# Attention beside projection: one unit every 67 steps instead of every 64

**Profiler page.** One profiled execution on the slowest core, in us unless ns is written; L12 is line 12 of the kernel. 1 busy time (PEld: TensorE's weight loads), 2 busy tenths in 40 slices (PEclk: granted clock), 3 DMA queues, 4 the chain that ended last, 5 costly groups with the idle time before them and its releaser, 6 DMA issues.

```text
span 2667.6 us, 54732 instructions; the slowest of 8 cores (2662.9 to 2667.6 us)
## 1 busy us (share of the span) xinstructions
PE 2370.4 (89%) x19764; PEld 1167.0 (44%) x19764; DVE 1460.2 (55%) x2797; ACT 1599.4 (60%) x1708; POOL 295.8 (11%) x375
## 2 busy tenths in 40 slices
PE   4899999999999999777667499998898888999998
PEld 2455555555554555443223244444343334444443
DVE  4555554355566533105777656665666665555552
ACT  3699999999999999994444322222223333444441
POOL 2000000000000000000000033332333330000000
PEclk9899999999999999998988699999999999999999
DMA  6211111033356300102333134443533334554441
GB/s 159 64 45 45 37 21 32 11 90 109 90 144 155 96 14 2 33 2 100 122 127 125 69 119 138 139 138 103 184 121 119 116 110 142 164 172 139 142 143 56
DMA packets 130072, 262.61 MB, mean 98 GB/s; under 512 B 41361, under 2 KB 74129, under 8 KB 129682
## 3 DMA queue, kind: packets, MB, share of 16 engines
q1 hardware_dynamic: 127362, 244.43, 28.0%
q0 software_dynamic: 2448, 14.68, 3.3%
HBM read 198.26 MB, written 75.50 MB: 103 GB/s over the span
## 4 chain that ended last, share of the span: by engine, by line
PE 67%; DVE 14%; ACT 10%; issue 6%; DMA 1%; DVEq 1%; ACTq 0%; POOL 0%; POOLq 0%; SPq 0%
PE p L805 17%; PE pwx L769 13%; PE acc L595 9%; PE sc L562 9%; ACT ptil L1376 7%; PE pf L510 6%; PE pcx L784 5%; PE pf L514 3%; DVE bnbuf L1101 2%; ACT hsb L1482 2%; DVE x2t L1119 2%; DVE bnbuf L1102 1%; ACT qx L1452 1%; DVE stat L1130 1%; DVE mincc L1227 1%
## 5 line engine op out<-in xcount | busy, mean ns | idle before, releaser
L1376 ACT ACTIVATE ptil<-sc,negM 128x1024 bf16<-128x1024 f32 x1024 | 1069.3, 1130 | 43.0 <-PE sc L564 34.5
L562 PE MATMUL sc<-qres,kres 64*128 64x512 bf16 x1024 | 392.3, 383 | 51.6 <-ACT ptil L1376 48.0
L595 PE MATMUL acc<-vres,ptil 128*128 128x65 bf16 x8192 | 419.4, 195 | 1.9 <-DVE atok L974 1.0
L595 PEld LDWEIGHTS acc<-vres,ptil 128*128 128x128 bf16 x8192 | 303.0, 97 | 220.2 <-issue 220.2
L564 PE MATMUL sc<-qres,kres 64*128 64x512 bf16 x1024 | 397.2, 388 | 0.0
L1482 ACT ACTIVATE hsb<-pcx,convb_s 128x512 bf16<-128x512 f32 x256 | 161.7, 685 | 380.6 <-PE pcx L784 379.7
L419 POOL TENSOR_SCALAR diag<-ident,convw_s 128x128 bf16<-128x128 bf16 x192 | 236.0, 1245 | 873.5 <-PE pcx L784 445.9
L510 PE MATMUL pf<-x,wsb 128*128 128x512 bf16 x896 | 268.3, 381 | 3.3 <-DVE qres L1020 1.9
L769 PE MATMUL pwx<-x,w1c 128*128 128x512 bf16 x1024 | 233.1, 381 | 40.3 <-DVE hsc L1214 40.3
L1517 ACT ACTIVATE q<-m,posRM 128x1024 f16<-128x1024 f16 x128 | 141.1, 1142 | 177.6 <-DVE m L1308 177.4
L769 PE MATMUL pwx<-att,w1c 128*128 128x512 bf16 x1024 | 232.5, 380 | 1.3 <-DVE hsc L1214 0.5
(11 more groups left out here) (177 smaller groups left out, 2419.2 us busy)
## 6 DMA issues: line engine op xcount, KB each, us to landing
xra<-w1t SPq DMA_DIRECT2D x64, 512.0 KB, 4.0
wst<-w2t SPq DMA_DIRECT2D x64, 512.0 KB, 4.3
hs_sp<-hsb SPq DMA_DIRECT2D x64, 512.0 KB, 2.9
xra<-x SPq DMA_DIRECT2D x32, 512.0 KB, 4.1
xrb<-x SPq DMA_DIRECT2D x32, 512.0 KB, 4.1
x_sp<-x2t SPq DMA_DIRECT2D x32, 512.0 KB, 2.9
w1c<-w1qt_sp SPq DMA_DIRECT2D x64, 256.0 KB, 4.4
att<-hs_sp SPq DMA_DIRECT2D x16, 1024.0 KB, 12.9
```

The source lines that it names most:

```text
L562: te.matmul(sc[:, 0:512], k.kres[0:64, kb:kb + 128], k.qres[0:64, qb:qb + 512], start=True, stop=True, tile_position=(0, 0))
L595: mm = te.matmul(k.acc[:, h * 512 + t * 65:h * 512 + (t + 1) * 65], P[:, h * 512 + t * 128:h * 512 + (t + 1) * 128], V[:, h * 65:(h + 1) * ...
L1376: a.activation(k.ptil[G % 4][:], k.sc[G % 2][:], AF.Exp, bias=k.negM[:, pi:pi + 1], scale=1.0).then_inc(q["ex"], 1)
```

**Old kernel.**

| what | value |
|---|---|
| time, median of 3 runs | 2672.24 us (2669.64 to 2714.07) |
| profiled execution | 2669.11 us, span of its slowest core 2667.6 us |
| TensorE, ScalarE, VectorE busy | 89%, 60%, 55% of the span |
| exponentials, x1024 | 1069.3 us busy, all before 1250 us |
| score product to score product in a fill step | 1.11 us |
| the same with a turn (the transpose of a finished block) | 1.33 us |
| the same with the two products of a norm | 1.43 us |

**Reference program.**

```python
x = hidden_states                                   # 16 x 2048 x 1024
h = layernorm(x)
q, k, v = h @ wq + bq, h @ wk, h @ wv + bv          # 16 heads of 64
q, k = apply_rope(q, k, cos, sin)                   # the last 1024 positions, in bf16
out = softmax(q @ k.T / sqrt(64)) @ v               # per head, 2048 x 2048
x = x + layernorm(out @ wo + bo)
x = x + layernorm(bit_linear(silu(conv(bit_linear(layernorm(x), w1))), w2))
```

**Modification.** A fill starts every 67 steps instead of every 64, 14 fills in all, so that the last begins at step 871 in place of 832. The rotations of k and q keep their place behind their group, except that one whose step within the block is not 2 to 11 moves on to step 2 of the next block. The norm of a unit goes into the first block that has its step 8 at least 53 steps after the start of the fill, and the shift into the block after it. GpSimd's loop is longer, to reach the last roots.

```diff
+NFILL, FILL = UNITS - LEAD, 67
+def fill_at(G):
+    f = min(G // FILL, NFILL - 1)
+    return f, G - f * FILL
+
+def rope_step(f, a):
+    G = f * FILL + a
+    kt = G % NKT
+    return G if 2 <= kt <= 11 else G + (2 - kt) % NKT
+
+def norm_block(f):
+    return (f * FILL + 53 - 8 + NKT - 1) // NKT
+
 def norm_at(b):
-    w = b // 4
-    if b == 1:
-        return 1
-    return w + LEAD if b % 4 == 3 and w + LEAD < UNITS else None
+    for f in range(NFILL):
+        if b == norm_block(f):
+            return f + LEAD
+    return 1 if b == 1 else None

 def shift_at(b):
-    w = b // 4
-    if b == 2:
-        return 1
-    return w + 1 if b % 4 == 0 and 1 <= w and w + 1 < UNITS else None
+    return norm_at(b - 1) if b > 1 else None
...
-    for b in range(4 * (UNITS - LEAD)):
+    for b in range(4 * UNITS):
...
 def tensor_fill(te, k, G):
-    w, a = divmod(G, NSTEP)
-    u, gi, sub = w + LEAD, a // 5, a % 5
-    if u < UNITS and gi < 12 and sub < 4:
-        n = w * 12 + gi
+    f, a = fill_at(G)
+    u, gi, sub = f + LEAD, a // 5, a % 5
+    if gi < 12 and sub < 4:
+        n = f * 12 + gi
...
 def vector_fill(v, k, o, G):
-        if a in (20, 25):
-            v.wait_ge(q["f_ev"], w * 12 + (a - 5) // 5)
-            vector_rope(v, k, o, k.kres, u, 2 + (a - 20) // 5)
-        if a in (36, 41):
-            v.wait_ge(q["f_ev"], w * 12 + 7 + (a - 36) // 5)
-            vector_rope(v, k, o, k.qres, u, 2 + (a - 36) // 5)
-        if a == 50:
-            vector_squares(v, k, u)
+    for j in (2, 3):
+        if G == rope_step(f, 10 + 5 * j):
+            v.wait_ge(q["f_ev"], f * 12 + j + 1)
+            vector_rope(v, k, o, k.kres, u, j)
+        if G == rope_step(f, 26 + 5 * j):
+            v.wait_ge(q["f_ev"], f * 12 + j + 5)
+            vector_rope(v, k, o, k.qres, u, j)
+    if a == 50:
+        vector_squares(v, k, u)
```

More of the change, by code:

```diff
@@ L1011, in vector_fill @@
         vector_squares(v, k, 1)
[L1012 to L1023, removed]
-        if a in (20, 25):
-            v.wait_ge(q["f_ev"], w * 12 + (a - 5) // 5)
-            vector_rope(v, k, o, k.kres, u, 2 + (a - 20) // 5)
-        if a in (36, 41):
-            v.wait_ge(q["f_ev"], w * 12 + 7 + (a - 36) // 5)
-            vector_rope(v, k, o, k.qres, u, 2 + (a - 36) // 5)
-        if a == 50:
-            vector_squares(v, k, u)
+    if gi < 12 and sub == 3:
+        kind, j = divmod(gi, 4)
+        v.wait_ge(q["f_mm"], f * 12 + gi + 1)
+        cols = slice(u % RING * T + j * 512, u % RING * T + (j + 1) * 512)
+        if kind == 0:
+            v.tensor_copy(k.kres[:, cols], k.pf[:]).then_inc(q["f_ev"], 1)
+        elif kind == 1:
+            v.tensor_scalar(k.qres[:, cols], k.pf[:], 0.125, k.bq_pre[:, u % OC:u % OC + 1],
+                            op0=OP.mult, op1=OP.add).then_inc(q["f_ev"], 1)
+        else:
+            vector_v(v, k, u, j, k.pf).then_inc(q["f_ev"], 1)
+    for j in (2, 3):
[7 more added lines that the diff above has]
+        vector_squares(v, k, u)
     if G == TOTAL - 2:
```

**Predicted.** TensorE and ScalarE were taken to share the attention stage's limit. Added bare steps gain nothing, 4 to 6 us less beside them, 3 to 6 us more for rotation pairs: 2669 us, range 2656 to 2680.

**Effect.** The changed kernel takes 2693.43 us (median of 4 runs) against 2670.99 us before: 22.4 us more, and 1.0084 of the time. The other three took 2692.10 to 2693.87 us.

The account below looks back on a forecast made before the run.

Parts of the forecast that it names:

- three added bare steps per unit gain nothing: Attention, steps without projection: three more per unit cost ScalarE's 1.0 us each, as in the tail; nothing gained.
- 13 us less: Attention: naive sum, pricing added bare steps at TensorE's 0.68 us against the tail's 1.0, 13 us gained; forecast rejected it.
- the pairs would collide: Fills 3, 8, 9: both rotations share one eviction interval; six pairs at 0.5 to 1 us, 3 to 6 us more.
- The way to the slower side: Attention: the six rotation pairs stall TensorE by 2 to 3 us each, some 15 us in all, for 2683 us.
- 4 to 6 us would be gained beside it: Attention: about six norms (0.31 us each) and six turns (0.22) in bare steps, fewer normalization collisions: 4 to 6 us less.

**Why the forecast of no change was wrong.**

**The main cause** is that the rule which places rotations puts both rotations of a pair into one interval between two evictions, for k and q of three fills. VectorE works its list in order, so the eviction of the single projection bank (the copy of a finished group out of it) came late (or, in block 14, the normalized tile), and TensorE stood. With the two rotations held at least five steps apart and all else as in the change, the kernel took 2672.30 us in place of 2693.43, 1.0009 of the time before in place of 1.0108; pairs in the same three fills put into the kernel with 64 steps made it 1.0099 times as long. The six blocks (of 16 steps) that hold the pairs took 23.6 us more than before, where the whole attention stage took 23.3 us more; the other 58 together gave back 0.2 us.

**That three added bare steps per unit gain nothing: right.** It was forecast that they would cost ScalarE's 1.0 us and not TensorE's 0.68. In the changed kernel the last four steps of a unit without projection take 1.00 to 1.01 us each in 11 of 14 fills, with TensorE waiting for the exponential where they were read one by one, and with the pairs apart the time was that of before to 0.1%, not 13 us less.

**That the pairs would collide: right in place, wrong in size. This is the step that failed.** The six pairs were named, and priced at 0.5 to 1 us each, 3 to 6 us in all. Taken apart, they gave back 1.1 to 5.2 us each, 20.0 us in all, and a seventh pair that the forecast had overlooked (q of fill 4) 1.6 us more. Two things were missing from the price.
- The interval was not added up. Two rotations of 2.7 us, the copy of a transposed block and the three operations of the weight work make 8.2 us between evictions that TensorE asks for about every 5; TensorE's wait was 3.32 us in block 39. In block 14 it waited 3.40 us behind two rotations for the normalized tile.
- The waits were priced at their own length. Behind four waits of 2.5 to 3.4 us TensorE's granted clock fell to 0.50, the lower of its two levels: a score product took 0.60 us for 0.39, steps up to 1.95 us for 1.11, until the clock was back. With added products that kept TensorE at work in these four waits, the hold-ups stayed, the granted clock was 1.00 from before to behind each of them, and the kernel took 2686.73 us in place of 2693.43. So 6.7 us of the loss were the clock's. On the clock gate the Trainium skill, "TensorE: Matmul & The Clock Gate", section "What's actually happening", says that the gate has two states, 1.2 GHz when the engine has been idle and 2.4 GHz when it has been busy, and this trace agrees: 0.50 from 809.0 to 813.5 us, behind a wait of 3.32 us, against 1.00 before it.

The way to the slower side that the forecast named, pairs that stall TensorE by 2 to 3 us each and some 15 us in all, was the right mechanism. With the clock held in the four waits the kernel still took 14.4 us more than with the pairs apart (2686.73 against 2672.30 us), and the clock's 6.7 us, which no part of the forecast had, came on top.

**That 4 to 6 us would be gained beside it: not found in the time.** Norms and turns in steps without projection, and fewer collisions with the normalization, were to bring this. In the changed kernel blocks 0 to 13 gained 4.2 us (254.6 to 250.4), but the blocks without the six pairs from 16 on lost 4.0 us. The forecast had no term for waits that the new spacing brings: with 64 steps, no group of the projection ends in the last step of a block; with 67 ten do, and their eviction then stands ahead of the scaling of the block's result in VectorE's list. Block 23's end, VectorE:

```profile
533.53 0.69 DVE L953 CAST vres<-pf 128x512 bf16<-128x512 f32 x1 [4.57 <-PE pf L529]
534.14 0.20 DVE L985 RECIPROCAL rinv<-acc 128x8 f32<-128x8 f32 x1
534.44 0.69 DVE L989 TENSOR_TENSOR atok<-acc,rinv 128x512 bf16<-128x512 f32 x1
```

and TensorE, which needs the accumulator back:

```profile
535.28 0.65 PE L610 MATMUL acc<-vres,ptil 128*128 128x65 bf16 x16 [0.84 <-DVE atok L989]
```

Of twelve such waits (11.0 us in all, against 1.0 before) ten follow a block whose last step ends a group. They stay at 11.0 us when the pairs are taken apart. In that kernel the ten blocks behind such a last step took 9.8 us more than before and the other 54 together 8.6 us less, so a gain seems to have been there and these waits to have cost it. That is a division of the time by blocks; how much of the waits reaches the time was not tried by itself.

**What to carry to other kernels.**

When a second stream of work is given a new period, list which of its parts now meet in one stretch of an in-order engine, and add up that engine's work between two operations that another engine waits for; a rule that moves each part by itself can bring two of them together. More slack at the end of a unit is worth only what the engine that then sets the pace leaves, here nothing. And a long wait of TensorE is priced with the slow steps that may stand behind it, not by its length alone.

**What was not expected of the hardware.**

Four waits of 2.5 to 3.4 us in the midst of a stretch that ran at the full granted clock were followed by its lower level (0.50) for one to three steps: 0.60 us for 0.39 a score product. The length of a wait alone does not tell: with the pairs at 64 steps a wait of 2.02 us had score products of 0.60 us behind it, and one of 2.52 us had products of 0.39; one of 1.6 us, in block 36, had products of 0.39 behind it in the changed kernel and of 0.60 in the kernel with the added products. The clock also fell where no wait was over 0.61 us: to a mean of 0.62 from 994.5 to 999.0 us of the changed kernel, behind four steps that each waited for the exponential, and to 0.57 from 1150 to 1154 us in the tail of the kernel before. Products into columns that nothing reads, 18 or 24 of 252 columns ahead of a wait, kept the granted clock at 1.00 from before to behind it and won 6.7 us over four waits, though they did nothing else.
